# A two-layer gated attention block: the order of loads, weight splits and softmax matmuls

## What was changed

The loads of the second layer (kv1, qo1) and the late constants are issued ahead of all four w1 chunks; the router weight and wsel follow, and w2 is last as before. wsel_raw has a buffer of its own instead of lying in P. The context is issued after the four loads of rows. In each pair of heads, both less_max come ahead of weigh. Of the four ScalarE splits of w2, one instead of three stands before the second layer's queries' transposed norm and one after the key columns, the other two are halved and put between exponentials of the second layer; the copy of wsel moves behind the second attention. GpSimd splits its w1 quarter before scaled_powers of the FFN weight instead of after it. The first layer's values are projected between the key and the query spreads, the last query spread comes after the first key scores, and VectorE copies the first columns before it writes the values.

```diff
-        wsel_raw = P[0:2 * E, :, :, 384:512].rearrange("p t i n -> p (t i) n")
+        wsel_raw = sb("wsel_raw", [2 * E, E * 128])
...
-            w1_chunk(0)
             for dst, src in ((maskc[:], mask_col), (sider, side_row.to_broadcast([128, S])), (maskr[:], mask_row.to_broadcast([128, S]))):
                 sp.dma_start(dst, src).then_inc(s["side_in"], 16)
-            w1_chunk(1)
-            for name, dst, src in (("ffn_w_in", wfr[:], w_ffn), ("late_in", late[:, 128:], late_in[:, 128:]), ("bv1_in", bv_row, late_in[0:1, 128:256])):
+            for name, dst, src in (
+                    ("late_in", late[:, 128:], late_in[:, 128:]), ("ffn_w_in", wfr[:], w_ffn), ("bv1_in", bv_row, late_in[0:1, 128:256]),
+                    ("kv1_in", wkv[1][:], kv1), ("qo1_in", wqo[1][:], qo1)):
                 sp.dma_start(dst, src).then_inc(s[name], 16)
-            w1_chunk(2)
-            w1_chunk(3)
-            for name, dst, src in (
-                    ("kv1_in", wkv[1][:], kv1), ("qo1_in", wqo[1][:], qo1),
-                    ("router_w_in", wrT[:], w_router), ("wsel_in", wsel_raw, wsel_in.rearrange("p (e n) -> p e n", e=E)), ("w2_in", w2raw[:], w2)):
+            for h in range(4):
+                w1_chunk(h)
+            for name, dst, src in (("router_w_in", wrT[:], w_router), ("wsel_in", wsel_raw[:], wsel_in), ("w2_in", w2raw[:], w2)):
                 sp.dma_start(dst, src).then_inc(s[name], 16)
...
-            def attention(l):
+            def attention(l, between):
...
                 key_scores(l, 0)
+                between()
                 keep_warm(WARM["first"][l], key_bank(0)[:, 0:S], start=False)
...
                     less_max(l, 2 * p + 1)
-                    if p >= 2:
-                        weigh(l, p // 2 - 1, p % 2)
-                    else:
+                    if p < 2:
                         keep_warm(WARM["pair"][l], key_bank(2 * p + 2)[:, 0:S], start=False)
                     if p < H // 2 - 1:
                         less_max(l, 2 * p + 2)
+                    if p >= 2:
+                        weigh(l, p // 2 - 1, p % 2)
...
-            pe.wait_ge(s["v0_in"], 16)
-            values(0, QS[:, 3])
             keep_warm(WARM["split"], QS[:, 2, 0:S])
             pe.wait_ge(s["rows_sb"], 1)
             pe.wait_ge(s["spread_set"], 4)
-            for kind in "kq":
-                pe.wait_ge(s[f"{kind}0_lo"], 1)
-                for t in range(NT):
-                    if (kind, t) == ("q", 3):
-                        pe.wait_ge(s["v0_sb"], 2)
-                    stack_spread(kind, 0, t)
+            pe.wait_ge(s["k0_lo"], 1)
+            for t in range(NT):
+                stack_spread("k", 0, t)
+            pe.wait_ge(s["v0_in"], 16)
+            values(0, QS[:, 3])
+            pe.wait_ge(s["q0_lo"], 1)
+            for t in range(NT - 1):
+                stack_spread("q", 0, t)
...
-            attention(0)
+
+            def last_spread():
+                pe.wait_ge(s["v0_sb"], 2)
+                stack_spread("q", 0, NT - 1)
+            attention(0, last_spread)
...
                     for i in range(4):
                         exp_head(l, t, i)
+                        if l == 1 and t in (1, 2) and i % 2 == 1:
+                            split_high(w2h, w2raw, t + 1, "w2_in", "w2h_sb", i // 2)
                 copy(pvs[:, 1], WV[1], "weighed_ps", 4 * l + 4, "pvs_sb")
                 if l == 0:
                     split_high(w1h, w1raw, 1, "w1_in", "w1h_sb")
                 else:
-                    split_high(w2h, w2raw, 3, "w2_in", "w2h_sb")
+                    copy(wsel[:], wsel_raw[:], "wsel_in", 16, "wsel_sb")
...
-            act.dma_start(cin[:], ctx_in).then_inc(s["ctx_in"], 16)
             act.wait_ge(s["rows_blank"], 1)
             for t in range(NT):
                 act.dma_start(rows_raw[32 * t:32 * t + NSEG], rows_in).then_inc(s["rows_in"], 16)
+            act.dma_start(cin[:], ctx_in).then_inc(s["ctx_in"], 16)
...
+            copy(xdT[:], KS[:, 0, 0:S], "xdT_ps", 1, "xdT_sb")
             split_high(w2h, w2raw, 0, "w2_in", "w2h_sb")
-            copy(xdT[:], KS[:, 0, 0:S], "xdT_ps", 1, "xdT_sb")
-            split_high(w2h, w2raw, 1, "w2_in", "w2h_sb")
-            copy(wsel[:].rearrange("p (e n) -> p e n", e=E), wsel_raw, "wsel_in", 16, "wsel_sb")
             for t in range(NT):
                 stack_column("k", 1, t)
-            split_high(w2h, w2raw, 2, "w2_in", "w2h_sb")
+            split_high(w2h, w2raw, 1, "w2_in", "w2h_sb")
...
-            values_0(QS[:, 3])
             first_queries(0)
+            values_0(QS[:, 3])
...
-            scaled_powers(0, "wdq_sb")
             n = E * FB * 128 // 4
             pool.wait_ge(s["w1_in0"], 16)
             pool.tensor_copy(w1h[:, 0:n], w1raw[:, 0:n]).then_inc(s["first_w1h_sb"], 1)
             low_part(w1l, w1raw, w1h, 0, "first_w1h_sb", 1, "w1l_sb")
+            scaled_powers(0, "wdq_sb")
```

More of the change, by code:

```diff
@@ L574, in _ @@
             keep_warm(WARM["spread"][1], QS[:, 1, 0:S])
-            attention(1)
+            attention(1, lambda: None)
             project(1)
@@ L654, in values_1, with split_high @@
                         act.activation(to[:, kt], of[:, kt], ACT.Identity, scale=keepc[:, kt:kt + 1]).then_inc(s["v1_sb"], 1)
-            def split_high(dst, src, k, wait, signal):
+            def split_high(dst, src, k, wait, signal, part=None):
                 n = E * FB * 128 // 4
-                copy(dst[:, k * n:k * n + n], src[:, k * n:k * n + n], f"w1_in{k}" if wait == "w1_in" else wait, 16, signal)
+                a, z = k * n, k * n + n
+                if part is not None:
+                    a, z = a + part * n // 2, a + part * n // 2 + n // 2
+                act.wait_ge(s[f"w1_in{k}" if wait == "w1_in" else wait], 16)
+                ins = act.activation(dst[:, a:z], src[:, a:z], ACT.Copy)
+                if part != 0:
+                    ins.then_inc(s[signal], 1)
             def attention(l):
@@ L978, in _ @@
                 low_half(kind, 0)
+            first_queries(0)
             values_0(QS[:, 3])
-            first_queries(0)
             ffn_weight = fp6(wfr[:].rearrange("p (n k) -> p n k", k=32), 0, wdq[:].rearrange("p (n k) -> p n k", k=32), "wdq_sb")
```

## The computation

```python
x = x + tanh(g_xattn[0]) * L0_xattn(layernorm(x), ctx)      # 16 heads of 8, fixed 4-segment mask
x = x + tanh(g_ffn[0])   * L0_ffn(layernorm(x))             # input and weight rounded to an FP6 grid, blocks of 32
x = x + tanh(g_xattn[1]) * L1_xattn(layernorm(x), ctx)      # 16 heads, key bias and padding mask
x = x + tanh(g_ffn[1])   * L1_ffn(layernorm(x))             # 8 experts of 128 -> 512 -> 128, top 2, layer norm
```

## Where the time went without the edit

| what | value |
|---|---|
| time, median of 3 runs | 111.59 us (110.31 to 116.69) |
| the profiled execution's own time | 110.67 us |
| its span on the slowest core, core 2 | 108.7 us |
| core 1: span, mean granted clock | 104.2 us, 1.000 |
| core 2: span, mean granted clock | 108.7 us, 0.944 |
| busy share: TensorE, VectorE, ScalarE, GpSimd | 87%, 66%, 50%, 44% |
| core 2, 28 to 32 us: TensorE busy, granted clock | 0.23 us, 0.97 |
| core 2, 32 to 36 and 36 to 40 us: granted clock | 0.50, 0.50 |
| core 1, 28 to 32 us: TensorE busy, granted clock | 1.17 us, 1.00 |
| core 1, 32 to 36 and 36 to 40 us: granted clock | 1.00, 1.00 |
| w1 chunks: from issue to landing, median | 10.0 us |

### Profiler output for the unedited kernel

How to read it: one execution, slowest core, us unless ns; L and a number is a source line. 1 busy time by engine, 2 the same in 40 slices (tenths; PEclk the granted TensorE clock), 3 DMA queues, 4 the chain that set the end, 5 groups by cost and what they waited for, 6 DMA issues and landing times.

```text
span 108.7 us, 2308 instructions; the slowest of 8 cores (104.2 to 108.7 us)
## 1 busy us (share of the span) xinstructions
PE 94.3 (87%) x845; PEld 76.7 (70%) x845; DVE 71.7 (66%) x217; ACT 54.9 (50%) x126; POOL 48.1 (44%) x71
## 2 busy tenths in 40 slices
PE   5999999999128999588999999869999999999730
PEld 5988986666117798487884655457998988898630
DVE  4437876556995990523787670353999399999761
ACT  0545365465202193962576675412799567864000
POOL 7659589800930521079999800174000053333220
PEclk9999999999985557999999999999999999999996
DMA  3975899997200000000000000000000000000001
GB/s 75 241 265 96 201 334 262 319 317 294 87 0 6 0 3 0 0 0 0 0 0 6 0 0 0 6 0 0 0 3 0 0 6 0 0 0 0 6 0 48
DMA packets 3501, 7.00 MB, mean 64 GB/s; under 512 B 785, under 2 KB 2194, under 8 KB 3362
## 3 DMA queue, kind: packets, MB, share of 16 engines
q1 hardware_dynamic: 3170, 6.55, 20.9%
q10 hardware_dynamic: 320, 0.30, 0.9%
HBM read 6.72 MB, written 0.13 MB: 63 GB/s over the span
## 4 chain that ended last, share of the span: by engine, by line
PE 54%; DMA 13%; SPq 9%; DVE 9%; issue 6%; ACT 4%; POOLq 1%; POOL 1%; DVEq 0%
DMA wqo<-in_qo 13%; PE KS L279 7%; PE KS L377 4%; PE W L394 4%; PE QS L472 4%; PE QS L478 4%; PE KS L495 4%; PE QS L475 3%; PE QS L336 3%; SPq L248 3%; PE QS L279 3%; PE KS L497 3%; PE KS L496 3%; SPq L254 2%; DVE yq L888 2%
## 5 line engine op out<-in xcount | busy, mean ns | idle before, releaser
L644 ACT ACTIVATE P<-KS 128x320 f32<-128x320 f32 (+1 forms) x24 | 12.3, 517 | 9.1 <-PE KS L377 9.0
L279 PE MATMUL QS<-zeros 128*128 128x256 f32 x66 | 12.8, 338 | 1.6 <-DVE zeros L967 1.2
L279 PE MATMUL KS<-zeros 128*128 128x256 f32 x70 | 12.9, 324 | 1.0 <-ACT stacks_sb L634 0.9
L954 DVE TENSOR_TENSOR stacks_sb<-P,stacks_sb 128x512 fp32r<-128x512 f32 x16 | 13.2, 822 | 0.6
L1048 POOL TENSOR_TENSOR w2l<-w2raw,w2h 128x1024 fp32r<-128x1024 f32 x4 | 9.4, 2375 | 8.1 <-ACT w2h L621 8.1
L680 ACT ACTIVATE P<-QS,late 128x256 f32<-128x256 f32 x32 | 12.7, 494 | 0.0
L812 DVE TENSOR_REDUCE row_max<-QS 128x2 fp32r<-128x512 f32 x16 | 10.2, 687 | 3.2 <-PE QS L336 3.2
L279 PEld LDWEIGHTS KS<-zeros 128*128 128x128 f32 x70 | 10.8, 223 | 2.2 <-ACT stacks_sb L634 1.1
L279 PEld LDWEIGHTS QS<-zeros 128*128 128x128 f32 x66 | 10.7, 233 | 2.3 <-DVE zeros L967 1.2
L377 PE MATMUL KS<-minus_eyes,row_max 128*128 128x256 f32 (+2 forms) x48 | 11.0, 310 | 0.0
L495 PE MATMUL KS<-stacks_sb,w2h 128*128 128x256 f32 x32 | 9.7, 304 | 0.8 <-DVE stacks_sb L954 0.8
(11 more groups left out here) (231 smaller groups left out, 229.6 us busy)
## 6 DMA issues: line engine op xcount, KB each, us to landing
w1raw<-in_w SPq DMA_DIRECT2D x4, 512.0 KB, 10.0
w2raw<-in_w SPq DMA_DIRECT2D x1, 2048.0 KB, 16.5
late<-in_late SPq DMA_DIRECT2D x1, 408.0 KB, 10.0
wkv<-in_kv SPq DMA_DIRECT2D x1, 320.0 KB, 11.9
wqo<-in_qo SPq DMA_DIRECT2D x1, 320.0 KB, 13.6
wkv<-in_kv SPq DMA_DIRECT2D x1, 256.0 KB, 3.4
wqo<-in_qo SPq DMA_DIRECT2D x1, 256.0 KB, 5.2
xin<-in_x SPq DMA_DIRECT2D x1, 128.0 KB, 3.0
```

The lines of the kernel that those rows point to most:

```text
L279: pe.matmul(dst, zeros[:, 0:128], zeros[:], start=start, stop=True, skip_group_check=True)
L644: act.activation(P[:, t % 2, i, a:z], key_bank(n)[:, a:z], ACT.Exp, scale=SCALE).then_inc(s["exp_sb"], 1)
L954: dve.tensor_tensor(hl[:, e % 2, f], hr[:, e % 2, f], hh[:, e % 2, f].bitcast(F32), ALU.subtract).then_inc(s["hl_sb"], 1)
```

## Measured

New time over old: 0.973, so faster.

| what | before | after |
|---|---|---|
| time, median of 10 runs each | 111.26 us | 108.24 us |
| ratio of after to before | | 0.973, 95% interval 0.967 to 0.978 |
| profiled execution: time; span of the slowest core | 110.67; 108.7 us | 107.61; 105.8 us |
| granted clock by core, lowest and highest | 0.941 to 1.000 | 0.959 to 0.980 |

The kernel became faster by 2.7%, about 3.0 us; the forecast was 103.8 us, and 108.24 us lies outside its range. Apart from the medians in the table's first row, the times, ratios and medians of spans leave out slow executions (one die over 1% longer than the other at a lower clock, or over 1.5% above the kernel's fastest); the profiles of three experiments (the late context alone, GpSimd's order alone, the split further ahead) are from such executions and are read core by core.

The account below looks back on a forecast made before the run. The prediction saw VectorE's delayed normalising of the first attention, not TensorE, as the bound where the change acts first. 110.7 - 3.7 - 3.1 - 0.8 = 103.1 us, set to 103.8 for the slowest core; range 101.2 to 107.4.

Parts of the forecast that it names:

- the context's load: At the start: the context's later load costs about as much as values between the spreads save, about 0.2 us.
- The slowest core: Whole kernel: the slowest of eight cores rarely gets everything, so 103.8 us instead of the summed 103.1 us.
- the first tail: End of first attention: no wait for query weights (1.6 us), no multiply slowed by GpSimd (2.1 us); 3.7 us off.
- the clock behind it: FP6 layer and output projection: full clock once TensorE's idle time is mostly gone; 2.6 us plus about 0.5.
- ScalarE's cleared tail: Before the second layer's key columns: the copy into wsel and one weight split no longer stand ahead; about 0.8 us.
- the subtractions in a row: Pairs of heads: four subtractions in a row move no work and were given nothing.
- the way described: Slower case, about 113 us: late first expert chunk, split meets VectorE, clock falls, head pairs wait 0.3 us; chance 0.02.

Follow-up runs that it names:

- GpSimd's order alone: Kernel before, with only GpSimd's split of its w1 quarter moved ahead of scaled_powers of the FFN weight: 109.2 us in a single execution, against 111.2 to 112.7.
- the split further ahead: Changed kernel with the context loaded first and GpSimd's w1 split moved before the six gate multiplications: 104.72, 108.61, 112.23 and 114.13 us.

## Afterwards

### Why the prediction was right and wrong

**The main cause of the outcome.** The kernel became faster because GpSimd's split of the first expert weights no longer stops VectorE at the end of the first attention: VectorE's multiply took 2.45 to 2.47 us beside it on all eight cores before and 0.29 us after. With this split alone moved ahead of GpSimd's scaled powers in the kernel before, the median core's span was 3.5 us shorter (104.5 against 108.0 us, from one execution). It became faster by only 3.0 us because the same change delays the start. On the mean core, it took 4.5 us out of the stretch behind the first attention's last row maximum (2.5 us of waits up to the last division, 2.0 us behind it, mostly slow clock) and 1.6 us out of the two attentions. It gave back 3.3 us at the start, where the context's load was moved behind the four loads of rows, and 0.6 us where the clock now falls ahead of the second attention. That leaves about 2.2 us. With the late context put alone into the kernel before, the first row maximum moved from 12.26 to 15.87 us; with the context put back in the changed kernel it came at 12.74 us, and the median core's span was 101.4 us against 104.8 on the same chip.

**The step that failed: the context's load.** The prediction set the later load of the context, now issued behind four others, against the projection of the first layer's values between the key and the query spreads: 0.2 us lost and 0.2 us won, sum zero. It measured +3.3 us together. The trace of the kernel before would have told: on core 2 TensorE transposed the context at 5.86 us, without a wait, and on three of the eight cores it already waited for it, up to 1.40 us. On core 2 the load had landed 1.1 us before that, the most of any core. So there was hardly any slack, while the move put four issues (1.5 us) and a wait for a cleared buffer (0.3 us) ahead of it: the load was issued 1.9 us later and TensorE's transposition came 1.9 us later in the mean. On six of the eight cores the TensorE clock from 9 to 13 us was then 0.50 to 0.68, and behind the transposition another 1.4 us were lost. The landing itself was not what failed: 5.1 us in the mean before, 5.4 after. The 0.2 us that the values' new place should save can't be seen: with the context back in front the first row maximum came at 12.74 us, before the change at 12.26.

**The slowest core.** The prediction added 0.7 us for it. In the changed kernel that is what it measures: the typical core lies at 104.9 us and the slowest at 105.6 us in the median execution, and the time is some 2 us more than that span. With the context put back, the typical core reached 101.4 to 101.9 us, which with those 2 us is close to the forecast of 103.8, but the slowest stood at 105.9 and 106.6 us on one chip and at 107.1 us on the other. Two things were seen on it: GpSimd's split met VectorE again (1.90 us for a copy of 0.22, one core), and TensorE paused for 0.99 us, followed by half clock (one core). So undoing the failed step alone does not give the forecast time, and it is not shown what would.

**Right on the core read, too large for the others: the first tail.** The prediction counted 3.7 us off the path to the output projection, 1.6 for the wait for the query weights and 2.1 for the multiply slowed by GpSimd. On core 2, from which it was read, 4.0 us went (7.93 to 3.94), on the mean core 2.5. The wait for the weights existed on one core of eight only, the one whose page is shown, so that term was sized from a core that was not typical. With that split alone moved, the collision moved to other VectorE instructions (2.03 to 2.39 us) and TensorE still idled 1.2 to 2.3 us. In the changed kernel GpSimd starts at about 20 to 21 us and VectorE comes to natural_k at 25.5 to 28.2, so they don't meet. The late start helps to keep them apart: with the context put back, VectorE came at 23.5 to 25.0 us, and on five of eight cores its copy was slowed again (0.47 to 1.90 us).

**Right: the clock behind it.** The prediction gave 3.1 us for full clock in the FP6 layer and the projection. From the last division to the next norm the time was 13.2 to 13.6 us on four cores before, 12.3 on two and 10.4 on the two whose clock held; after it was 10.4 us on all eight. So the mechanism and its size on a core where the clock had fallen, 3.0 us, were right (3.1 on core 2, from which it was read); the mean core won 2.0.

**Wrong: ScalarE's cleared tail.** The prediction gave 0.8 us for the copy of wsel and a split taken from ahead of the key columns. Where the clock held, the stretch before the second attention shrank from 7.27 to 7.05 us, that is 0.2 us, since 14 multiplications with zeros stand there anyway (1.94 us). On five of eight cores the clock fell at 42 to 46 us, the 14 took up to 3.36 us, and the stretch grew to 8.3 to 8.6 us. Why the clock falls there now and not before was not isolated.

**Wrong: the subtractions in a row.** The prediction said that they move no work and gave them nothing. With the weighing of the values put back between the two subtractions of each pair of heads, 1.7 us came back: 0.7 in the first layer and 1.0 in the second. They move no work, but the second exponential of each pair no longer has the weighing in front of its subtraction. The waits bear this out: on most cores ScalarE waits 7.2 us in all for the subtractions in the changed kernel and 9.1 us with the weighing alone put back. (Before the change it was 11.6 us, but other parts of the change bear on that too.)

**On the slower side,** the way described (the first chunk too late, a collision, weighing that delays) did not come about in the changed kernel. Its first part appeared only when the split was moved further ahead: on one core GpSimd waited 2.55 us for the chunk and then collided.

### What to carry to other kernels

Before a load is moved behind others, read when its first consumer starts and what it waits for: a consumer without slack turns the issue time and the fallen clock behind it into lost time, here some 3.3 us for one moved line. Read a wait on several cores before it is given a price, since the slowest core's page can show one that the others lack. And when a stage starts earlier, look for what it will now meet: here, with the context loaded first again, an earlier VectorE met GpSimd's split again.

### What was not expected of the hardware

- A VectorE instruction can stand still as long as GpSimd's subtraction of two SBUF tensors runs, however small it is: 2.03 us for one of 128x4, 1.90 us for a copy of 0.22, 2.45 us for a multiply that takes 0.29 elsewhere, while row maxima read from PSUM kept their 0.28 and 0.41 us beside the same subtraction, and so did a maximum over 128x128 in SBUF (0.27 us). The Trainium skill, page "GPSIMD Engine Reference", section "Key points", says that GpSimd shares its SBUF interfaces with VectorE and contends with instructions in a two-port mode or with two SBUF inputs; the traces agree for the multiply, which has two SBUF inputs, and show that the wait can last for nearly the whole GpSimd instruction. In which mode the copy and the 128x4 instruction ran, they don't show.
- In three of the nine profiles TensorE paused at the same instruction of the first attention, while the loads ran, for nothing that the profile's waits name: 0.72 us on a core of the changed kernel, 0.99 us on a core with the context first, and 0.30, 0.45 and 0.65 us on three cores with the split moved ahead. Twice (0.99 and 0.65 us) the clock then fell to half for 8 us or more, on the others it did not. The DMA rows give a lead. On these five cores a packet of the queue named "q8 instruction" appears 1.5 to 2.2 us before the point where that matmul runs on a core without a pause, that is 2.4 to 2.7 us before TensorE goes on. On the other 35 cores of the five profiles with this order of matmuls it appears 2.2 to 4.8 us before that point. So TensorE may be waiting for its next instructions, but no experiment moved that packet, and the cause stays open.
- With nearly the same work, one order leaves every core at a middling time (the changed kernel: 80 cores over ten executions, median span 104.8 us, none with a mean clock under 0.955), the other makes most cores faster and some much slower (the context loaded first: 32 cores over four executions, median 101.7 us, 5 under 0.955). The slowest of eight cores was no faster for it: 105.1 to 106.4 us in the first, 105.9 to 107.1 us in the second.
